# An attention block and a quantised feed-forward block on eight cores: reordering TensorE's work at the seam of two blocks, and four more load buffers for the absolute sums

## The chip, the cores and the metric

The kernel runs on all 8 cores of one Trainium2 chip. Each core takes 4 of the 32 sequences (8192 rows of 1024) and works alone. The metric is the device time in microseconds of the slowest core.

## The reference, cut to what matters

```
x = x + _layernorm(_attn(_layernorm(x), ...))
x = x + _layernorm(_ffn(_layernorm(x), w1, w2))

def _attn(x, lambda_log, gamma, W_in, b_in, W_out, b_out):      # D = 1024, L = 2048
    u = einsum('bld,ed->ble', x, W_in) + b_in
    h[t] = exp(lambda_log) * h[t-1] + gamma * u[t]               # a scan over the 2048 steps
    return einsum('bld,ed->ble', h, W_out) + b_out + x

def _quant_weight(w):
    s = clip(mean(abs(w)), EPS)
    return clip(round(w / s), -1, 1) * s
def _quant_act(x):
    scale = 127 / clip(max(abs(x), axis=-1), EPS)
    return clip(round(x * scale), -128, 127) / scale
def _ffn(x, w1, w2):                                             # 1024 -> 4096 -> 1024
    return bitlinear(gelu(bitlinear(x, w1)), w2)                 # both operands quantised
```

The scale of a weight needs the mean of its absolute values over all 4 M elements before one of them can be made ternary.

## The kernel before, in words

The program has two stages, and each engine runs its own list of instructions, written out by hand and tied to the others by semaphores. A wait holds all that stands behind it on the same engine.

**Stage one** handles the rows in 16 blocks (`NBLK`) of 512 rows, 4 tiles of 128 rows each (`TPB`). For a tile, VectorE takes mean and variance (`stats1`, L829 to L843), GpSimd makes the reciprocal deviation (`stats1`, L341), ScalarE normalises in place (`ln1`, L1304), TensorE transposes in two halves into the PSUM tiles `pst` (`transposes`, L670) and ScalarE moves each half to `lnT` (`evac`, L1309). For a block, TensorE makes 8 W_in groups of 8 matmuls each (L705 to L715), in two PSUM buffers `psu`; ScalarE scales each group into one of two buffers `gu` (`gamma_u`, L1318); VectorE scans it into `yT` (`scan`, L845). Group c of TensorE waits for `gamma_u` c-2, and `gamma_u` c waits for `scan` c-2. Then come 4 W_out tiles of 16 matmuls (`w_out`, L683), each behind the transposes of one tile of the next block (L723 to L726). The result leaves PSUM `psa` by VectorE below tile 40 and by ScalarE from there on (`attn_out`, L879 and L1341), and is stored to DRAM from ScalarE's queue (`store_ao`, L1347).

Beside this runs the preparation of w1 and w2, in 32 chunks of 512 KB each. ScalarE loads each chunk from its own queue into one of `NA` = 3 buffers (`abs_load`, L1326) and sums its absolute values (`abs_sum`, L1336). The load for chunk c+3 is issued when chunk c has been summed. w1 takes tiles 0 to 15 (8 chunks a block, blocks 0 to 3), w2 tiles 16 to 39 (5 or 6 a block). VectorE adds the sums up (L937), and in blocks 4 and 10 makes the scale. Then SyncE loads the chunks again and VectorE turns them ternary in two instructions (`ternary`, L859, at L872 and L875): w1 in tiles 18 to 41 (5 or 6 chunks a block), w2 in tiles 42 to 59 (7 a block).

GpSimd's queue loads the next rows of x: in a block b its list is `stats1` of the three remaining tiles of block b+1, then `load_x` for the four tiles of block b+2 (each once its buffer was transposed, L357), then `stats1` of the first of these.

VectorE's list for a block b (L931 to L966): a first quarter of the ternary chunks, `stats1` of the second tile of block b+1, four scans, `stats1` of its third, four scans, `stats1` of its fourth, then the other ternary chunks in between the `attn_out`, and `stats1` of the first tile of block b+2 ahead of the last `attn_out`. ScalarE's list is at L1369 to L1426.

**Stage two** (from L816) does the feed-forward block in 32 pairs of tiles: `w1` (L728) in fp8, gelu, quantisation, transposes by DMA, and the w2 product in a seven-product form that needs differences of quarters of w2 (`build_t1`, L1137, 4 instructions in a row).

Of the kernel before, what the change touches and what calls it, by code (L numbers as in the profile page):

```python
# [20 lines left out]
def build_program(NB=4, L=2048, D=1024, H=4096):  # L21
# [39 lines left out]
    NA, NW, NS2 = 3, 5, 3  # L61
    NBO = 40
# [16 lines left out]
    with es:  # L79
# [152 lines left out]
        abs_ld = [S(f"abs_ld{i}") for i in range(NA)]  # L232
# [95 lines left out]


        @blk.gpsimd  # L330
        def _(g):
# [34 lines left out]
            for b in range(NBLK - 1):  # L366
                n1 = TPB * (b + 1)
                n2 = TPB * (b + 2)
                stats1(n1 + 1)
                stats1(n1 + 2)  # L370
                stats1(n1 + 3)
                if b + 2 < NBLK:
                    for tt in range(TPB):
                        load_x(n2 + tt)
                    stats1(n2)

# [292 lines left out]
        def _(t):  # L669
# [13 lines left out]
            def w_out(b, tt):  # L683
                ta = TPB * b + tt
                if ta >= 2:
                    evicted(t, ta - 2)
                mm = None
                for k in range(DT):
# [4 lines left out]
                    for hf in range(2):  # L693
# [3 lines left out]
                                      start=(k == 0), stop=(k == DT - 1))  # L697
                mm.then_inc(s_a)

            t.wait_ge(id_ld, 16)  # L700
            for tt in range(TPB):
                transposes(tt)
            for b in range(NBLK):
                t.wait_ge(s_lte, 2 * TPB * (b + 1))
                for k in range(DT):  # L705
                    c = DT * b + k
                    if b == 0:
                        t.wait_ge(s_wic, k + 1)
                    if c >= 2:
                        t.wait_ge(s_gu, c - 1)  # L710
                    mm = None
                    for j in range(DT):
                        mm = t.matmul(psu[c % 2][:], winT4[:, k, j, :], lnT3[:, j, :],  # L713
                                      start=(j == 0), stop=(j == DT - 1))
                    mm.then_inc(s_u)  # L715
                    if k == 3 and b in SUMB:
                        t.wait_ge(s_red, SUMB.index(b) + 1)
                        t.matmul(pst[0][:, 0:1], ones[:],
                                 rsum[:, SUMB.index(b):SUMB.index(b) + 1],
                                 start=True, stop=True).then_inc(s_sum)  # L720
# [107 lines left out]
        def _(v):  # L828
# [16 lines left out]
            def scan(b, k):  # L845
                c = DT * b + k
                v.wait_ge(s_gu, c + 1)
                if b >= 1:
                    v.wait_ge(s_y, c - DT + 1)
                init = 0.0 if b % SEGB == 0 else yT3[:, k, TA - 1:TA]  # L850
# [66 lines left out]
            for k in range(4):  # L917
                scan(0, k)
            stats1(TPB)
            for k in range(4, DT):  # L920
                scan(0, k)
                w_out_copy(2 * (k - 4))
# [8 lines left out]
            for b in range(1, NBLK - 1):  # L931
# [8 lines left out]
                first = 0 if b in SUMB else len(todo) // 4  # L940
                ternaries(todo[:first])
                stats1(n1 + 1)
                for k in range(4):
                    scan(b, k)
                stats1(n1 + 2)
                scan(b, 4)
# [5 lines left out]
                stats1(n1 + 3)  # L952
                if TPB * b < NBO:
                    rest = todo[first:]
                    q = [len(rest) * i // 4 for i in range(5)]
# [7 lines left out]
                else:  # L963
                    ternaries(todo[first:])
                    if b + 2 < NBLK:
                        stats1(n2)  # L966
# [170 lines left out]
            def build_t1():  # L1137
                v.wait_ge(s_u, DT * NBLK)
                v.wait_ge(s_tern, 2 * NCH)
                for c in range(3):  # L1140
                    w2_sum(tw1_3, b12, b11, c)
                w2_sum(tw1_3, b12, b11, 3).then_inc(s_tw)
# [21 lines left out]
            v.wait_ge(s_cst, 1)  # L1164
            resid(0)
            scan(NBLK - 1, 0)
            scan(NBLK - 1, 1)
            resid(1)
            for k in range(2, DT):
                scan(NBLK - 1, k)  # L1170
# [28 lines left out]
            build_t1()  # L1199
# [96 lines left out]
        def _(a):  # L1296
# [29 lines left out]
            def abs_load(c):  # L1326
                if c < NA:
                    a.wait_ge(s_wod if c % 2 == 0 else s_woc, c // 2 + 1)
                else:
                    a.wait_ge(s_abs, c - NA + 1)  # L1330
                src = w1_d if c < NCH else w2_d
                cc = c % NCH
                a.dma_start(stg[c % NA][:], src[:, 1024 * cc:1024 * (cc + 1)]
                            ).then_inc(abs_ld[c % NA], 16)

            def abs_sum(c):  # L1336
                a.wait_ge(abs_ld[c % NA], 16 * (c // NA + 1))
# [290 lines left out]
```

## Time and profile before

| | |
|---|---|
| median of 3 runs | 2336.87 us (2336.62 to 2341.55) |
| the profiled execution's own time | 2332.09 us |
| its span on the slowest core, 2 | 2330.6 us |
| spans of the eight cores | 2299.5 to 2330.6 us |
| TensorE busy in the span | 2238.2 us (96%) |
| VectorE, ScalarE, GpSimd busy | 73%, 50%, 26% |
| HBM read, written | 189.35 MB, 67.11 MB |

Stage one ends near 641 us of the span, stage two fills the rest. TensorE's busy line of the page, in tenths of forty slices of 58 us, reads `6889998999989999999999999999999999999997`. The engine's granted clock, in the same slices, is `8977799999999999999999999999999999999999`. So all that is not full lies in the first quarter, in stage one. A share of busy time over the whole span says little here; the stretches of stage one have to be read one by one.

### The profile page before, as it was taken

What the parts mean: (1) busy time and instruction counts of PE and PEld (TensorE: products, weight loads), DVE (VectorE), ACT (ScalarE), POOL (GpSimd) and SP (SyncE); (2) the same over time, 40 slices, a digit from 0 to 9 for tenths busy, and PEclk for the clock granted to TensorE, in tenths of its full rate; (3) what the DMA queues carried; (4) which work ended last, traced back from release to release, by engine and by line L of the source; (5) the groups of instructions that cost most, each with busy time, mean ns of one, the idle gap of its engine ahead of it and who ended that gap; (6) DMA issues with size and microseconds to landing.
All of it is one profiled execution on the core that took longest, in us unless ns stands there. A gap on an engine that the chain in (4) does not pass through costs nothing.

```text
span 2330.6 us, 33522 instructions; the slowest of 8 cores (2299.5 to 2330.6 us)
## 1 busy us (share of the span) xinstructions
PE 2238.2 (96%) x10260; PEld 1223.4 (52%) x10260; DVE 1698.9 (73%) x2408; ACT 1167.6 (50%) x1119; POOL 596.1 (26%) x1117
## 2 busy tenths in 40 slices
PE   6889998999989999999999999999999999999997
PEld 4667877878734444444444444444444444444443
DVE  5445787988889876777777767777777677777753
ACT  5555555655554445554454455544544555445442
POOL 2112232433312222222222222222323222222211
PEclk8977799999999999999999999999999999999999
DMA  9764777676443445455444454556555666655533
GB/s 294 232 213 147 220 267 245 235 270 226 172 109 82 118 107 128 100 115 123 107 100 118 108 128 100 115 121 127 118 136 124 147 137 133 139 127 118 127 75 71
DMA packets 404849, 342.54 MB, mean 147 GB/s; under 512 B 341824, under 2 KB 341952, under 8 KB 404672
## 3 DMA queue, kind: packets, MB, share of 16 engines
q1 hardware_dynamic: 346928, 131.10, 26.6%
q0 software_dynamic: 39024, 142.10, 20.2%
q10 hardware_dynamic: 18720, 67.20, 8.7%
q8 instruction: 85, 1.39, 0.2%
q14 instruction: 92, 0.75, 0.1%
HBM read 189.35 MB, written 67.11 MB: 110 GB/s over the span
## 4 chain that ended last, share of the span: by engine, by line
PE 82%; DMA 8%; DVE 3%; issue 3%; ACT 3%; ACTq 1%; SPq 0%; POOL 0%; DVEq 0%; POOLq 0%
PE psh L737 37%; PE psB L746 18%; PE psA L746 14%; PE psu L713 7%; PE psa L694 3%; DMA stg<-w1T 2%; DMA aoscr<-ao 1%; DMA stg<-w2T 1%; DMA stg<-woutT 1%; PE psh L746 1%; ACT stg L1338 1%; PE pst L679 1%; DMA wst<-w2T 1%; ACT gu L1323 1%; DMA xr<-x 1%
## 5 line engine op out<-in xcount | busy, mean ns | idle before, releaser
L737 PE MATMUL psh<-w1q,qdT 128*128 128x512 fp8e4 x4096 | 893.8, 381 | 9.0 <-ACT hb L1448 5.8
L737 PEld LDWEIGHTS psh<-w1q,qdT 128*128 128x128 f16 x4096 | 400.8, 98 | 497.1 <-issue 16.6
L1448 ACT ACTIVATE hb<-psh,zerov,g 128x1024 f32<-128x1024 f32 x256 | 307.9, 1203 | 495.8 <-PE psh L737 495.8
L713 PE MATMUL psu<-lnT,winTr 128*128 128x512 f32 x1024 | 268.1, 424 | 53.5 <-ACT gu L1323 50.3
L1033 DVE TENSOR_REDUCE mxh<-hb 128x1 f32<-128x1024 f32 x256 | 304.9, 1211 | 13.5 <-ACT hb L1448 10.7
L1455 ACT ACTIVATE hb<-hb,magic,a 128x2048 f16<-128x2048 f32 x128 | 267.3, 2089 | 37.6 <-DVE a L1053 34.6
L713 PEld LDWEIGHTS psu<-lnT,winTr 128*128 128x128 f32 x1024 | 211.4, 209 | 107.0 <-issue 61.9
L694 PE MATMUL psa<-woutTr,yT 128*128 128x512 f32 x1024 | 259.0, 408 | 0.0
L746 PE MATMUL psA<-w2q,a 128*128 128x512 fp8e4 x1024 | 231.1, 379 | 0.0
L746 PE MATMUL psB<-tw,a 128*128 128x512 fp8e4 x960 | 217.0, 379 | 0.0
L694 PEld LDWEIGHTS psa<-woutTr,yT 128*128 128x128 f32 x1024 | 196.9, 197 | 37.3
L416 POOL TENSOR_TENSOR gsq<-g 128x2 f32<-128x2 f32 x31 | 31.7, 1024 | 617.6 <-DVE mvf L1119 617.6
L1001 DVE TENSOR_REDUCE mx<-R 128x1 f32<-128x1024 f32 x64 | 77.8, 1216 | 121.6 <-ACT R L1431 121.4
L1323 ACT ACTIVATE gu<-psu,gbv,vecst 128x512 f32<-128x512 f32 x128 | 98.9, 777 | 131.9 <-PE psu L713 88.3
L746 PEld LDWEIGHTS psA<-w2q,a 128*128 128x128 f16 x1024 | 100.0, 98 | 121.0
L851 DVE TENSOR_TENSOR_SCAN yT<-lamx,yT,gu 128x512 fp32r<-128x512 f32 x96 | 119.5, 1275 | 54.9 <-ACT gu L1323 54.3
L746 PEld LDWEIGHTS psB<-tw,a 128*128 128x128 f16 x960 | 93.7, 98 | 113.5
L1465 ACT COPY psB<-psA 128x512 f32<-128x512 f32 x30 | 17.1, 570 | 267.6 <-PE psA L746 267.6
L392 POOL TENSOR_SCALAR nm<-mv 128x1 f32<-128x1 f32 x64 | 15.7, 246 | 396.0 <-DVE mv L997 396.0
L345 POOL TENSOR_SCALAR ve<-mv 128x1 f32<-128x1 f32 x64 | 38.9, 607 | 298.3 <-DVE mv L843 298.3
L746 PE MATMUL psB<-w2q,s 128*128 128x512 fp8e4 x480 | 108.5, 379 | 1.1 <-DVE w2q L1133 1.1
L746 PE MATMUL psB<-tw,s 128*128 128x512 fp8e4 x480 | 108.5, 379 | 0.0
(135 smaller groups left out, 2769.2 us busy)
## 6 DMA issues: line engine op xcount, KB each, us to landing
aoscr<-ao ACTq DMA_DIRECT2D x64, 512.0 KB, 9.4
y<-R POOLq DMA_DIRECT2D x63, 512.0 KB, 5.2
ab<-aoscr POOLq DMA_DIRECT2D x62, 512.0 KB, 4.7
R<-x POOLq DMA_DIRECT2D x62, 512.0 KB, 5.6
xr<-x POOLq DMA_DIRECT2D x60, 512.0 KB, 10.5
stg<-w1T SPq DMA_DIRECT2D x32, 512.0 KB, 10.4
stg<-w1T ACTq DMA_DIRECT2D x32, 512.0 KB, 7.1
stg<-w2T ACTq DMA_DIRECT2D x32, 512.0 KB, 12.0
```

The source lines that it names most:

```text
L345: g.tensor_scalar(ve1[:, i:i + 1], mv1[:, 2 * i + 1:2 * i + 2], EPS, None, op0=ALU.add).then_inc(s_pm)
L416: g.tensor_tensor(gsq[:], gg, gg, op=ALU.mult).then_inc(s_pm)
L694: mm = t.matmul(psa[ta % 2][:, 512 * hf:512 * (hf + 1)], yT3[:, k, 128 * tt:128 * (tt + 1)], woutT3[:, k, 512 * hf:512 * (hf + 1)], start= ...
L713: mm = t.matmul(psu[c % 2][:], winT4[:, k, j, :], lnT3[:, j, :], start=(j == 0), stop=(j == DT - 1))
L737: mm = t.matmul(psh[q % 2][:, 512 * hf:512 * (hf + 1)], qdT3[ta % 2][:, j, :], w1q3[:, j, 1024 * c + 512 * hf:1024 * c + 512 * (hf + 1)], ...
L746: mm = t.matmul(bank, act[:, k, :], wt[:, k, :], start=(first and k == 0), stop=(k == KH - 1), skip_group_check=True)
L851: v.tensor_tensor_scan(yT3[:, k, :], lamx[:, k:k + 1].to_broadcast([128, TA]), gu[c % 2][:], init, op0=ALU.mult, op1=ALU.add).then_inc(s_y)
L1001: v.tensor_reduce(mx3[:, t % 4:t % 4 + 1], R[t % 8][:], axis=AX.X, op=ALU.max, apply_absolute_value=True).then_inc(s_mx3)
L1033: v.tensor_reduce(mxh[:, m + c:m + c + 1], hb[t % 2][:, 1024 * c:1024 * (c + 1)], axis=AX.X, op=ALU.max, apply_absolute_value=True).then_i ...
L1323: a.activation(gu[c % 2][:], psu[c % 2][:], AF.Identity, bias=gbv[:, k:k + 1], scale=vecs[:, DT + k:DT + k + 1]).then_inc(s_gu)
L1448: a.activation(hb[t % 2][:, 1024 * c:1024 * (c + 1)], psh[q % 2][:], AF.Gelu, bias=zerov[:], scale=g3[:, t % 4:t % 4 + 1]).then_inc(s_gel)
L1455: a.activation(y16(t, hf), hb[t % 2][:, 2048 * hf:2048 * (hf + 1)], AF.Identity, bias=magic[:], scale=a4[:, t % 2:t % 2 + 1]).then_inc(s_y16)
```

## The change

It touches the order of four engines' lists and the buffers of the absolute sums; the arithmetic stays.

- TensorE: of the next block's W_in groups, 0 and 1 move ahead of W_out tile 3; W_out tiles 0 and 1 are cut in halves of 8 matmuls, and the four transposes of the next block stand ahead of the four halves.
- VectorE: the first scan of a block also waits for the last W_out tile of the block before; `stats1` of the first and second tile of block b+2 both stand in block b, the first ahead of `attn_out` 2, the second ahead of `attn_out` 3; a sixth of the ternary chunks, not a quarter, stands ahead of the scans. In block 0 six scans come ahead of the copies of W_out. In block 15 three scans come ahead of the first `resid`. `build_t1` is cut in four and spread.
- GpSimd: its `stats1` follow the same order.
- ScalarE: the absolute sums move behind the `evac`, and `gamma_u` 0 and 1 of the next block stand in between them; in stage two `round4(1, 1)` goes behind `gelu(2, 0)`.
- The absolute sums' loads: seven buffers, the three of before and the last four slots of the W_in staging buffer, `wi_stg`. That memory is also where w1 goes in ternary form (`w1q`), so a slot is given out up to three tiles ahead of the chunk that overwrites it, and VectorE waits there for the sum.

```diff
+    WI0 = 4
+    for c in range(2 * NCH):
+        tile = c // 2 if c < NCH else spread(c - NCH, ABS2)
+        free = list(range(NA)) + [NA + k - WI0 for k in range(WI0, 8)
+                                  if tile <= spread(4 * k, TERN1) - 3]
+        slot = min(free, key=lambda i: (last_use.get(i, -1), i))
...
# tensor
+            w_in(0, 0)
+            w_in(0, 1)
             for b in range(NBLK):
+                for k in range(2, DT):
+                    w_in(b, k)
...
-                for tt in range(TPB):
-                    if b + 1 < NBLK:
-                        transposes(TPB * (b + 1) + tt)
-                    w_out(b, tt)
+                if b + 1 < NBLK:
+                    transposes(n1)
+                    w_out(b, 0, lower)
+                    transposes(n1 + 1)
+                    w_out(b, 0, upper)
+                    transposes(n1 + 2)
+                    w_out(b, 1, lower)
+                    transposes(n1 + 3)
+                    w_out(b, 1, upper)
+                    w_out(b, 2, whole)
+                    w_in(b + 1, 0)
+                    w_in(b + 1, 1)
+                    w_out(b, 3, whole)
# vector
+                    if k == 0:
+                        v.wait_ge(s_a, TPB * b)
...
+                    if q % 4 == 0 and q // 4 >= WI0:
+                        v.wait_ge(s_abs, abs_last[NA + q // 4 - WI0] + 1)
...
-                first = 0 if b in SUMB else len(todo) // 4
+                first = 0 if b in SUMB else len(todo) // 6
                 ternaries(todo[:first])
-                stats1(n1 + 1)
-                for k in range(4):
-                    scan(b, k)
+                scan(b, 0)
+                scan(b, 1)
+                if b == 1:
+                    stats1(n1 + 1)
+                scan(b, 2)
                 stats1(n1 + 2)
+                scan(b, 3)
...
+                for i in range(2):
+                    ternaries(rest[q[i]:q[i + 1]])
+                    if TPB * b < NBO:
+                        attn_out(TPB * b + i)
+                ternaries(rest[q[2]:q[3]])
+                if b + 2 < NBLK:
+                    stats1(n2)
                 if TPB * b < NBO:
-                    for i in range(3):
-                        ternaries(rest[q[i]:q[i + 1]])
-                        attn_out(TPB * b + i)
-                    ternaries(rest[q[3]:])
-                    if b + 2 < NBLK:
-                        stats1(n2)
+                    attn_out(TPB * b + 2)
+                ternaries(rest[q[3]:])
+                if b + 2 < NBLK:
+                    stats1(n2 + 1)
+                if TPB * b < NBO:
                     attn_out(TPB * b + 3)
...
# vector, stage two
+            build_t1(0)
             max_h(1, 0)
+            build_t1(1)
             max_h(1, 1)
             quant4(0, 0)
+            build_t1(2)
...
-            build_t1()
+            build_t1(3)
# scalar, blocks 0 to 14
-                gamma_u(b, 0)
+                abs_sums(ch[cut[0]:cut[1]])
+                gamma_u(b, 2)
                 if b >= 1:
                     store_ao(n0 - 1)
-                gamma_u(b, 1)
-                abs_sums(ch[cut[0]:cut[1]])
-                gamma_u(b, 2)
                 gamma_u(b, 3)
...
                 evac(n1)
                 ln1(n1 + 2)
+                evac(n1 + 1)
+                ln1(n1 + 3)
                 evict(n0)
-                evac(n1 + 1)
-                abs_sums(ch[cut[2]:cut[3]])
+                evac(n1 + 2)
                 store_ao(n0)
-                ln1(n1 + 3)
-                abs_sums(ch[cut[3]:cut[4]])
+                abs_sums(ch[cut[1]:cut[2]])
+                evac(n1 + 3)
                 evict(n0 + 1)
-                evac(n1 + 2)
+                abs_sums(ch[cut[2]:cut[4]])
                 store_ao(n0 + 1)
+                evict(n0 + 2)
                 abs_sums(ch[cut[4]:cut[5]])
-                evict(n0 + 2)
-                evac(n1 + 3)
+                gamma_u(b + 1, 0)
                 store_ao(n0 + 2)
                 abs_sums(ch[cut[5]:cut[6]])
+                gamma_u(b + 1, 1)
                 abs_sums(ch[cut[6]:cut[7]])
                 evict(n0 + 3)
```

## Rows read from the trace of the kernel before

**Rows 1.** Waits, whole span: who waited for whom, us in total, times, longest.
```profile
PE psu L713 <- ACT gu L1323: 50.3, 18, 7.3
...
ACT stg L1338 <- DMA stg<-w1T: 30.5, 10, 4.9
...
ACT stg L1338 <- DMA stg<-w2T: 19.7, 3, 9.2
...
PE psh L737 <- ACT hb L1448: 5.8, 2, 3.6
```

**Rows 2.** Busy time by stretch, core 2: length, engines (instructions), clock, DMA share, GB/s.
```profile
core 2: us, PE busy (x) PEld busy (x) DVE busy (x) ACT busy (x) POOL busy (x), PEclk, DMA share, GB/s
45.50:97.10 51.60, 39.24 (x163) 31.20 (x162) 23.65 (x32) 28.44 (x40) 10.35 (x22) 0.87 0.79 246
97.10:227.90 130.80, 116.14 (x484) 96.21 (x482) 62.05 (x77) 74.20 (x106) 26.26 (x49) 0.81 0.61 189
227.90:422.50 194.60, 177.61 (x803) 146.54 (x802) 149.67 (x171) 110.46 (x154) 57.48 (x80) 0.90 0.75 248
422.50:558.10 135.60, 132.66 (x644) 110.64 (x643) 118.04 (x141) 80.72 (x102) 55.54 (x65) 0.99 0.63 230
558.10:627.40 69.30, 66.03 (x322) 54.57 (x321) 57.73 (x66) 37.30 (x46) 25.57 (x28) 1.00 0.53 190
525.50:558.10 32.60, 32.60 (x163) 27.36 (x162) 29.51 (x35) 19.65 (x24) 13.49 (x16) 1.00 0.56 210
701.00:1500.00 799.00, 797.73 (x3683) 360.17 (x3684) 612.50 (x909) 382.33 (x303) 190.90 (x398) 1.00 0.47 111
```

**Rows 3.** Timeline of ScalarE and TensorE, seam of blocks 1 and 2.
```profile
122.59 1.15 ACT L1338 ACTIVATE stg<-stg,zerov 128x1024 f32<-128x1024 f32 x1 [2.44 <-DMA stg<-w1T]
...
124.40 0.78 ACT L1323 ACTIVATE gu<-psu,gbv,vecst 128x512 f32<-128x512 f32 x1 [0.57 <-ACT stg L1338]
...
125.32 5.01 PE L713 MATMUL psu<-lnT,winTr 128*128 128x512 f32 x12 [6.53 <-ACT gu L1323]
```

**Rows 4.** Chain of work that ended last: start, us, what.
```profile
183.94 1.05 PE pst L679 x8
184.99 4.20 PE psa L694 x16
...
511.04 14.51 PE psu L713 x64
```

**Rows 5.** Timeline of TensorE, block 1.
```profile
83.50 13.60 PE L713 MATMUL psu<-lnT,winTr 128*128 128x512 f32 x48 [6.74 <-ACT gu L1323]
```

**Rows 6.** Groups of VectorE's instructions, 311.8 to 347 us, shapes apart.
```profile
L851 DVE TENSOR_TENSOR_SCAN yT<-lamx,yT,gu 128x512 fp32r<-128x512 f32 x9 | 11.1, 1273 | 1.2 <-ACT gu L1323 1.2
L875 DVE SCALAR_TENSOR_TENSOR w1q<-stg,nthr,w1q 128x1024 fp8e4<-128x1024 f32 x6 | 7.7, 1285 | 0.6
L885 DVE TENSOR_TENSOR ao<-psa,wst 128x1024 f32<-128x1024 f32 x4 | 4.9, 1222 | 1.2 <-PE psa L694 1.2
L872 DVE TENSOR_SCALAR w1q<-stg,thr 128x1024 fp8e4<-128x1024 f32 x6 | 4.5, 746 | 0.0
L837 DVE BATCH_NORM_STATS2 bn<-xr 128x6 f32<-128x512 f32 x4 | 2.7, 678 | 0.0
```

**Rows 7.** Timeline, block 7: transposes begin, x loads issued, the statistics of that load.
```profile
346.89 1.03 PE L679 MATMUL pst<-identt,xr 128*128 128x128 f32 x8
...
354.19 1.35 POOL L359 DMA_DIRECT2D xr<-x  x2 [0.23 <-issue]
...
364.85 0.69 DVE L837 BATCH_NORM_STATS2 bn<-xr 128x6 f32<-128x512 f32 x1 [0.79 <-DMA xr<-x]
```

**Rows 8.** Line L359 (x loads), issue to landing: in blocks 7, 9 and 12.
```profile
DMA to landing us min/median/max: 10.5/16.8/17.9
...
DMA to landing us min/median/max: 8.7/10.7/11.8
...
DMA to landing us min/median/max: 7.1/8.2/8.9
```

**Rows 9.** Busy time by stretch on core 5, of the other die.
```profile
97.10:227.90 130.80, 112.81 (x524) 93.16 (x523) 67.35 (x83) 79.50 (x115) 31.26 (x54) 0.92 0.61 193
```

More of the change, by code:

```diff
@@ L681, in transposes, with w_out @@
                     mm.then_inc(s_tp)
-            def w_out(b, tt):
+            def w_out(b, tt, ks):
                 ta = TPB * b + tt
-                if ta >= 2:
+                if ta >= 2 and ks[0] == 0:
                     evicted(t, ta - 2)
                 mm = None
-                for k in range(DT):
+                for k in ks:
                     if tt == 0:
@@ L702, in _ @@
                 transposes(tt)
+            w_in(0, 0)
+            w_in(0, 1)
             for b in range(NBLK):
[L704 to L720, printed above, removed]
+                n1 = TPB * (b + 1)
+                for k in range(2, DT):
+                    w_in(b, k)
                 if b in SUMB:
                     t.wait_ge(s_sc, SUMB.index(b) + 1)
-                for tt in range(TPB):
-                    if b + 1 < NBLK:
-                        transposes(TPB * (b + 1) + tt)
-                    w_out(b, tt)
+                if b + 1 < NBLK:
[11 more added lines that the diff above has]
+                    w_out(b, 3, whole)
+                else:
+                    for tt in range(TPB):
+                        w_out(b, tt, whole)
             def w1(ta):
@@ L915, in ternaries @@
                     ternary(q)
-            for k in range(4):
+            for k in range(6):
                 scan(0, k)
             stats1(TPB)
-            for k in range(4, DT):
-                scan(0, k)
-                w_out_copy(2 * (k - 4))
+            w_out_copy(0)
+            scan(0, 6)
+            w_out_copy(2)
+            scan(0, 7)
+            w_out_copy(4)
+            w_out_copy(6)
             stats1(TPB + 1)
@@ L1135, in w2_sum, with build_t1 @@
                                        saturate=False)
[L1137 to L1142, printed above, removed]
+            def build_t1(c):
+                if c == 0:
+                    v.wait_ge(s_u, DT * NBLK)
+                    v.wait_ge(s_tern, 2 * NCH)
+                part = w2_sum(tw1_3, b12, b11, c)
+                if c == 3:
+                    part.then_inc(s_tw)
             def build_t2():
@@ L1164, in _ @@
             v.wait_ge(s_cst, 1)
+            for k in range(3):
+                scan(NBLK - 1, k)
             resid(0)
-            scan(NBLK - 1, 0)
-            scan(NBLK - 1, 1)
+            for k in range(3, 6):
+                scan(NBLK - 1, k)
             resid(1)
-            for k in range(2, DT):
-                scan(NBLK - 1, k)
+            scan(NBLK - 1, 6)
+            scan(NBLK - 1, 7)
             r2_of(0)
@@ L1364, in abs_sums @@
                     abs_sum(c)
-                for c in chunks:
-                    if c + NA < 2 * NCH:
-                        abs_load(c + NA)
+                for c in range(2 * NCH):
+                    if abs_prev[c] in chunks:
+                        abs_load(c)
             for b in range(NBLK - 1):
@@ L1489, in ln4_last @@
                                  bias=B4[:, j:j + 1], scale=A4[:, j:j + 1]).then_inc(s_t4)
-            gamma_u(NBLK - 1, 0)
+            gamma_u(NBLK - 1, 2)
             store_ao(NT - 5)
-            for k in range(1, DT):
+            for k in range(3, DT):
                 gamma_u(NBLK - 1, k)
@@ L1523, in _ @@
             round4(1, 0)
-            round4(1, 1)
             for p in range(1, NP - 1):
@@ L1529, in _ @@
                 gelu(cur, 0)
+                if p == 1:
+                    round4(1, 1)
                 gelu(cur, 1)
```

100 lines of the change are left out of this document (74 added, 26 removed).

## The prediction, as made before the change was run

> **What bounds the kernel now.** I read the waits first. TensorE stands 50.3 us waiting for `gamma_u`, in 18 waits, and ScalarE stands 30.5 and 19.7 us waiting for the chunks of w1 and w2 that it is to sum [rows 1]. Everything else that TensorE waits for is small. The stretches say where this lies [rows 2]; I cut them at T0, the end of a block's last W_in group. Blocks 2 to 4 take 130.8 us, of which TensorE is idle 14.7; blocks 5 to 9 take 194.6, with 17 idle; blocks 10 to 13 take 135.6, with 2.9 idle; block 12 to 13 alone shows a full engine, 32.6 of 32.6 us. Stage two is full (797.7 of 799 us), so no gain is left there. The timeline of a seam shows the mechanism [rows 3]: ScalarE waits for a load, sums, only then does `gamma_u` 0 and 1, and TensorE has waited 6.53 us for them. The chain of work runs through the same load: with three buffers it is issued some three sums ahead of its use, near the end of the block before. VectorE is not idle by choice either: in a block with ternary work it is busy 29.5 of 32.6 us [rows 2].
>
> The clock matters. In blocks 2 to 4 it was 0.81, in stage two 1.00 [rows 2]. A W_out tile with its transposes took 4.20 + 1.05 us at the low clock [rows 4], so a block is at best 4 x 5.25 + 4 x 4.20 = 37.8 us there, against 32.6 at full clock.
>
> **The change, part by part.** All is against the profiled execution, 2332.1 us; the median of the runs is 4.8 us above it, and I add that at the end.
>
> *Seven buffers, absolute sums moved.* A load is now issued seven sums ahead, most of a block, against landings of some 12 us, so ScalarE's wait goes wherever all seven are given out (through tile 27) and shrinks as they fall to three (from tile 37). The DMA queues have room: share 0.61 in blocks 2 to 4. What is late next in blocks 2 to 4? ScalarE: a block has 8 `gamma_u` of 0.78, and with 8 sums, 8 `evac`, 4 `ln1` and its DMA issues its work comes to some 32 us, which I read from 74.2 us busy over three blocks (24.7 a block) plus 12 issues and as many semaphore hops of about half a us each. That is under 37.8, so at the low clock TensorE's matmuls are the bound: 3 x 37.8 = 113.4 against 130.8, **-17.4**. At full clock it would be about 34 a block, ScalarE's own pace.
>
> *Block 1.* Its idle of 12.4 us [rows 2] holds one wait of 6.74 [rows 5] for the first sums, whose loads compete with all the others at a share of 0.79. Seven loads in flight bring the same bytes no sooner, but only the sums ahead of `gamma_u` 2 matter now, which TensorE needs two groups later. I take **-9**, bounds 0 and -12.4. Block 0: six scans no longer stand behind the W_out copies, which still gate W_out itself: **-1**, bounds -4 and +1.
>
> *W_in 0 and 1 ahead of W_out 3.* TensorE does the same matmuls; halves cost nothing but order. The move gives `gamma_u` 0 and 1 the length of W_out 3 as cover, 18.1 / 4 less transposes, 3.65 us. But `scan` 0 now waits for W_out 3, because it overwrites `yT`, and W_in 4 needs `gamma_u` 2, which needs `scan` 0. Before, TensorE had four W_in groups (7.25 us, half of the 14.51 in [rows 4]) between the end of W_out 3 and W_in 4; now it has two, 3.63 us. Of this, `attn_out` 3, `scan` 0 and `gamma_u` 2 with hops take 1.2 + 1.3 + 1.0 = 3.5 [rows 3, 6]: just enough, if VectorE is free at that moment. One `stats1` (two L837/L838 of 0.68 and an aggregate, 1.6 us) has moved away from there, to pay for it.
>
> *`stats1` of two tiles of block b+2 moved forward on VectorE, in order.* This is what I expect to be late next. From T0 VectorE ends its scans and the last `stats1` at +4.1, then in a block of w1's ternary work does three chunks (2.03 us each [rows 6], 2.1 with hops) and two `attn_out` and stands at `stats1(n2)` at about +14.3. The x load for it was issued 7.3 us after the transposes of the block began [rows 7], behind GpSimd's own `stats1`, and landed 10.7 us later in block 9, 16.8 in block 7 [rows 8]. In the kernel before, VectorE came to it at +17.2, and still waited 0.79 us [rows 7]. Now it waits until 7.3 + L, L being the landing, and behind it are queued `attn_out` 2, two chunks, `stats1`, `attn_out` 3, `scan` 0: the chain to the next T0 is 7.3 + L + 1.6 + 1.2 + 4.2 + 1.6 + 1.2 + 1.2 + 0.9 + 7.25 = 26.4 + L. With L = 10, just below block 9's, as a block of 36 us moves fewer bytes a second than its 34 did, that is 36.4 us. So blocks 5 to 9: one at the low clock, 37.8, and four of 36.4 = 183.4 against 194.6, **-11.2**. In blocks 10 to 13 (no `attn_out` on VectorE) the same chain is 6.6 + L + 1.6 + 4.2 + 1.6 + 2.1 + 1.2 + 0.9 + 7.25 = 25.4 + L, with block 12's 8.2 us 33.6; I take 34 as block 10 is heavier: 136 against 135.6, **+0.4**. GpSimd's list only follows VectorE's, its queue's loads stand where they stood; ScalarE's `store_ao` are issued between the same `attn_out`, and SyncE's loads are paced by the ternary chunks.
>
> *The new wait of a ternary chunk* for the sum that last used its memory: the slot was given out at least three tiles before, so **0**; if a sum were late, one chunk of 2.1 us would stand, four times in all.
>
> *Blocks 14 and 15 and the start of stage two.* Idle is 3.3 of 69.3 us [rows 2]. The scans now come ahead of the first `resid`, but the second `resid` ends up ahead of scans 6 and 7 and can delay W_out 0 and the first quantisation by up to 2.4 us. I take **-1.5**, bounds -3.3 and +2.4. `build_t1` in four pieces and `round4(1, 1)` behind `gelu(2, 0)` aim at the two waits of 5.8 us together [rows 1]; the pieces ahead of the last maxima delay `scale4(1)` by about what the swap saves. **0**, bounds -5.8 and +3.
>
> Sum: -17.4 - 9 - 1 - 11.2 + 0.4 - 1.5 = -39.7, so 2292.4 for an execution like the profiled one, and 2336.9 - 39.7 = **2297** as a median.
>
> **The rivals.**
> *A, all of the cover arrives.* The x loads land in time, because ScalarE's loads are no longer bunched with them. For it: the DMA share is 0.61 to 0.75 [rows 2]. Against: 16.8 us in block 7. Then blocks 6 to 9 go at VectorE's own work, 33.5 us (the same chain with +14.3 in place of 7.3 + L is 33.4), and 10 to 13 at 32.6: another 4 x 2.9 + 4 x 1.4 = 17 us, 2280.
>
> *B, the clock.* With TensorE's waits gone the granted clock stays at 0.81 through the rest of stage one. For it: core 2 had 0.81 with 116.1 us busy of 130.8, core 5 of the other die 0.92 with fewer busy [rows 2, 9]. Against: block 12 was full at 1.00 [rows 2]. Price: nine blocks, 6 to 14, at 37.8 instead of 4 x 36.4 + 4 x 34 + 32.6 = 314.2, so +26: 2323. The Trainium skill (TensorE: Matmul & The Clock Gate, Part 1) speaks of a peak-current limiter that takes a whole die to 13/16 clock once three of its cores run dense matmuls, and holds it while the load lasts; by that rule every block of stage one would be at this rival's price. The trace agrees with it in the value, 0.81, and on one die only, but not in the stretch of stage two, where all cores are full at 1.00.
>
> *C, slower: VectorE's scan stands behind the x loads.* The loads' landing time grows with the traffic that the freed engines press together. At L = 16.8 as in block 7, blocks 5 to 9 take 43.2 us each and 10 to 13 take 42.2: 216 + 168.8 against 330.2, +54.6, less the 28.9 gained elsewhere: +25.7, 2363 as a median. It decides from 9L + 233.6 = 359, L = 13.9 us on average. For it: block 7's median was 16.8 [rows 8]. Against: block 9's was 10.7, and L falls as a block gets longer, so that it corrects itself.
>
> *D, the wait is only moved.* ScalarE still waits for chunks, because not buffers but bytes in flight are short. Blocks 1 to 4 then keep their time and the sum is -13; with some of C the time would be anywhere from 2320 to 2337. Against: a share of 0.61 where the waits were longest.
>
> **How the numbers follow.** Forecast 0.51, A 0.18, B 0.12, C 0.09, D 0.10. Under 0.2% (4.7 us) cannot be told from no change. Half of D is within that: faster 0.86, same 0.05, slower 0.09. The range goes to A with half of the bounds of blocks 0, 1 and 15 below it, 2272, and to just above B, 2324; C and half of D are left out.
>
> **What the profile would show.** Right: no wait of ScalarE for the chunks in blocks 2 to 7; blocks 2 to 4 at some 37.8 us where the clock is 0.81 and 34 where it is 1.00; a new wait of VectorE at L837 for x, of some 3 us a block in blocks 5 to 9, and TensorE waiting for `gamma_u` behind it. Wrong: L837 does not wait (A), the low clock reaches beyond block 5 (B), L837 waits 6 us or more a block (C), L1338 still waits for DMA (D).

## The result, and the profile after

The change took 2326.94 us in the median of five executions (2323.97 to 2330.77), against 2336.87 for the kernel before; the ratio is 0.9955, with a 95% interval of 0.9937 to 0.9972. The forecast was 2297 in a range of 2272 to 2324: the sign held, the size did not, and the time lies above the range. The profiled execution took 2323.97 us, its span 2322.4 on core 4. Some executions of every kernel run in a slower state, in which cores of a die show a lower clock; the times of the experiments below are medians of the other, fast ones, and the ratios compare these alone.

First the waits of core 4 from 20 to 650 us (who waited for whom, us in total, times, longest):

```profile
ACT xr L1375 <- POOL nb L375: 45.2, 17, 5.5
...
PE pst L708 <- ACT lnT L1382: 23.6, 11, 3.9
DVE bn L888 <- DMA xr<-x: 22.3, 6, 9.6
...
PE psu L741 <- ACT gu L1392: 16.5, 8, 4.1
...
ACT stg L1411 <- DMA stg<-w2T: 6.1, 3, 3.8
...
ACT stg L1411 <- DMA stg<-w1T: 4.3, 2, 3.6
```

The large waits of [rows 1] are mostly gone: TensorE for `gamma_u` fell from 50.3 to 16.5 us, ScalarE for the chunks of w1 from 30.5 to 4.3, for those of w2 from 19.7 to 6.1. In their place TensorE waits 23.6 us for `lnT`, in its transposes, and ScalarE waits 45.2 us for GpSimd in `ln1`. Before, ScalarE waited 14.2 us for GpSimd there, and TensorE 3.5 us for `lnT`. VectorE's waits for x grew too, from 4.8 us to 22.3; more on them below.

The same stretches as in [rows 2], cut again where the transposes for the next block begin (from block 1 on, that is the end of a block's last W_in group):

```profile
core 4: us, PE busy (x) PEld busy (x) DVE busy (x) ACT busy (x) POOL busy (x), PEclk, DMA share, GB/s
47.60:95.26 47.66, 40.28 (x160) 32.76 (x161) 20.34 (x28) 28.51 (x40) 10.14 (x22) 0.82 0.96 306
95.26:199.64 104.38, 104.38 (x483) 87.47 (x482) 61.02 (x77) 73.61 (x106) 25.89 (x48) 0.92 0.79 238
199.64:385.01 185.37, 177.57 (x801) 145.97 (x800) 149.55 (x171) 110.07 (x154) 53.26 (x80) 0.91 0.81 249
385.01:544.84 159.83, 145.51 (x643) 119.39 (x642) 118.62 (x141) 81.83 (x102) 55.94 (x64) 0.89 0.57 195
544.84:621.14 76.30, 69.72 (x322) 57.01 (x320) 55.86 (x62) 37.89 (x46) 22.64 (x25) 0.95 0.48 173
```

Block 1 takes 47.7 us, blocks 2 to 4 take 104.4 with TensorE full, blocks 5 to 9 take 185.4. So at the end of block 9 the kernel stands at 385.0 us; the forecast's terms put it at 383.9 (422.5 less 38.6). From there most is lost again: blocks 10 to 13 take 159.8 us instead of 135.6, and TensorE is idle 14.3 of them where it was idle 2.9 (the other 12.8 us are the same matmuls at a mean clock of 0.89, where it was 0.99); blocks 14 and 15 take 76.3 instead of 69.3.

The timeline of core 4 from T0 of block 12, which is the start of block 13, shows the main reason (start, us, engine, line, instruction, and in brackets the idle time before it and who ended it):

```profile
506.03 1.03 PE L708 MATMUL pst<-identt,xr 128*128 128x128 f32 x8
...
508.75 1.04 PE L708 MATMUL pst<-identt,xr 128*128 128x128 f32 x8
...
509.86 0.21 DVE L894 BATCH_NORM_AGGREGATE mv<-bn 128x2 f32<-128x12 f32 x1 [0.17 <-DVE bn L889]
...
510.24 0.63 POOL L367 TENSOR_SCALAR ve<-mv 128x1 f32<-128x1 f32 x1 [7.75 <-DVE mv L894]
...
511.02 1.86 POOL L371 TENSOR_TENSOR rstd<-ve,mhalf 128x1 f32<-128x1 f32 x1
...
513.05 1.31 POOL L375 TENSOR_SCALAR nb<-mv,rstd 128x1 f32<-128x1 f32 x1 [0.17 <-POOL rstd L371]
...
514.46 1.24 ACT L1375 ACTIVATE xr<-xr,nb,rstd 128x1024 f32<-128x1024 f32 x1 [3.74 <-POOL nb L375]
...
515.61 1.10 ACT L1417 ACTIVATE ao<-psa,zerov 128x1024 f32<-128x1024 f32 x1
...
516.61 0.68 ACT L1382 ACTIVATE lnT<-pst,zerov 128x512 fp32r<-128x512 f32 x1
...
517.43 1.94 PE L708 MATMUL pst<-identt,xr 128*128 128x128 f32 x8 [3.06 <-ACT lnT L1382]
519.02 7.84 PE L723 MATMUL psa<-woutTr,yT 128*128 128x512 f32 x24
```

Read it from the bottom up. The transposes of the next block's fourth tile need `evac` of its third, since `pst` must be free. On ScalarE `evac` 2 stands, as before, behind `ln1` 3 and an `evict` (`attn_out` on ScalarE, from tile 40 on). `ln1` 3 waits for GpSimd, GpSimd for the last `stats1` on VectorE, and that ended 4.0 us after T0, as it stands behind scan 7. From there to the transposes it is 7.4 us. The kernel before had these statistics at the same place, 4.1 us after T0, but from there 9.5 us until they were due, as its own timeline at the same place says (core 2):

```profile
525.39 1.03 PE L679 MATMUL pst<-identt,xr 128*128 128x128 f32 x8
...
529.23 0.21 DVE L843 BATCH_NORM_AGGREGATE mv<-bn 128x2 f32<-128x12 f32 x1 [0.17 <-DVE bn L838]
...
538.95 1.03 PE L679 MATMUL pst<-identt,xr 128*128 128x128 f32 x8
```

Its fourth transposes came 13.6 us after T0, with whole W_out tiles between them. With halves they are due at 8.3 (three times 2.72 us, as 506.03 to 508.75 shows, and a hop), and come at 11.4. Then the clock: after the wait it was granted at half for 5 us, so the 24 W_out matmuls took 7.84 us where 24 at full clock take 5.73.

```profile
517.43:522.50 5.07, 5.07 (x16) 4.39 (x17) 1.67 (x3) 1.82 (x3) 0.53 (x1) 0.50 1.01 360
```

From this T0 to the next it so takes 38.8 us: 32.6, the wait of 3.06, 2.1 for W_out and 0.9 for the transposes at the low clock. That is what comes at the ends of blocks 10 to 14, and so lengthens blocks 11 to 15, where ScalarE also empties `psa`; below tile 40 nothing stands between `ln1` 3 and `evac` 2, and the waits for `lnT` from 95 to 385 us are 3.4 us in four. That the halves made the statistics late is read from the two timelines; no run put the whole tiles back.

In block 11, the longest but for the first two with 44.7 us, a second wait comes on top. It is the one that the forecast counted on:

```profile
443.89 0.69 DVE L888 BATCH_NORM_STATS2 bn<-xr 128x6 f32<-128x512 f32 x1 [9.62 <-DMA xr<-x]
...
453.68 3.63 DVE L904 TENSOR_TENSOR_SCAN yT<-lamx,yT,gu 128x512 fp32r<-128x512 f32 x3
...
455.05 0.78 ACT L1392 ACTIVATE gu<-psu,gbv,vecst 128x512 f32<-128x512 f32 x1 [5.90 <-DVE yT L904]
...
455.97 10.41 PE L741 MATMUL psu<-lnT,winTr 128*128 128x512 f32 x32 [3.89 <-ACT gu L1392]
```

GpSimd issued that x load at 429.9 us, behind its share of the late statistics, and VectorE could use it only 14.0 us later, 22.3 us after T0. The scans stood behind it, and TensorE waited 3.9 us; the next 32 matmuls then took 10.4 us, where they take 7.3 at full clock.

At the start of the kernel the timeline of TensorE shows three more waits:

```profile
47.62 1.94 PE L708 MATMUL pst<-identt,xr 128*128 128x128 f32 x8 [6.24 <-ACT xr L1375]
...
62.10 1.65 PE L708 MATMUL pst<-identt,xr 128*128 128x128 f32 x8 [3.85 <-ACT lnT L1382]
...
86.22 9.20 PE L741 MATMUL psu<-lnT,winTr 128*128 128x512 f32 x32 [3.51 <-ACT gu L1392]
```

The W_in groups of block 0 end at 41.4 us, four earlier than before, since the scans no longer wait for the copies of W_out. But the first statistics of the next block now stand behind six scans and reach ScalarE 4.2 us later by way of GpSimd, so TensorE waits 6.2 us and the transposes begin at 47.6, where they began at 45.4.

### The profile page after: what moved, and what is told of

The parts are those of the page before. It is cut to its first block, busy times and chain, and to the rows that moved or that the text cites. A ratio compares the mean times of both kernels' runs of the same rounds, so it can differ in the third digit from the quotient of the medians.

```text
span 2322.4 us, 33541 instructions; the slowest of 8 cores (2301.5 to 2322.4 us)
## 1 busy us (share of the span) xinstructions
PE 2239.5 (96%) x10260; PEld 1226.7 (53%) x10260; DVE 1699.1 (73%) x2408; ACT 1169.8 (50%) x1119; POOL 592.9 (26%) x1117
## 3 DMA queue, kind: packets, MB, share of 16 engines
q1 hardware_dynamic: 346928, 131.10, 27.4%
## 4 chain that ended last, share of the span: by engine, by line
PE 84%; DVE 5%; DMA 4%; issue 3%; ACT 2%; POOL 1%; SPq 0%; DVEq 0%; ACTq 0%; POOLq 0%
PE psh L788 37%; PE psB L797 18%; PE psA L797 13%; PE psu L741 8%; PE psa L723 5%; PE pst L708 1%; PE psh L797 1%; DMA stg<-w2T 1%; DMA xr<-x 1%; DMA wi_stg<-winT 1%; DMA stg<-w1T 1%; DVE tw L1196 1%; ACT gu L1392 1%; POOL rstd L371 1%; DVE bn L888 1%
## 5 line engine op out<-in xcount | busy, mean ns | idle before, releaser
L741 PE MATMUL psu<-lnT,winTr 128*128 128x512 f32 x1024 | 264.9, 420 | 17.5 <-ACT gu L1392 16.5
L723 PE MATMUL psa<-woutTr,yT 128*128 128x512 f32 x1024 | 269.8, 417 | 0.9 <-DVE yT L904 0.9
L723 PEld LDWEIGHTS psa<-woutTr,yT 128*128 128x128 f32 x1024 | 201.7, 202 | 42.1 <-issue 1.7
L904 DVE TENSOR_TENSOR_SCAN yT<-lamx,yT,gu 128x512 fp32r<-128x512 f32 x96 | 119.9, 1276 | 32.7 <-ACT gu L1392 23.2
L367 POOL TENSOR_SCALAR ve<-mv 128x1 f32<-128x1 f32 x64 | 33.0, 516 | 358.2 <-DVE mv L894 358.2
L708 PE MATMUL pst<-identt,xr 128*128 128x128 f32 x512 | 73.1, 286 | 42.7 <-ACT lnT L1382 24.6
## 6 DMA issues: line engine op xcount, KB each, us to landing
aoscr<-ao ACTq DMA_DIRECT2D x64, 512.0 KB, 10.1
stg<-w1T SPq DMA_DIRECT2D x32, 512.0 KB, 11.4
```

What stands on the lines that cost most here:

```text
L708: mm = t.transpose(pst[hf][:, 128 * r:128 * (r + 1)], xr[ta % 4][:, 128 * k:128 * (k + 1)], ident[:])
L723: mm = t.matmul(psa[ta % 2][:, 512 * hf:512 * (hf + 1)], yT3[:, k, 128 * tt:128 * (tt + 1)], woutT3[:, k, 512 * hf:512 * (hf + 1)], start= ...
L904: v.tensor_tensor_scan(yT3[:, k, :], lamx[:, k:k + 1].to_broadcast([128, TA]), gu[c % 2][:], init, op0=ALU.mult, op1=ALU.add).then_inc(s_y)
```

## The experiments

Each ratio is to runs of the kernel before on the same chip, with its 95% interval. Four chips were used: the first four kernels ran on one, the next four on a second, the next three on a third, the last three on a fourth. A block is counted from T0 to T0, so a wait at T0 of block 10 falls into block 11.

**The last statistics early.** Theory: the late `stats1` of the fourth tile costs time at the ends of blocks 10 to 14.

```diff
-                scan(b, 6)
-                scan(b, 7)
                 stats1(n1 + 3)
+                scan(b, 6)
+                scan(b, 7)
```

> Theory S (statistics late): in blocks 10 to 14 ScalarE does ln1 of the fourth tile ahead of the evac of the third, and ln1 waits 3.7 us for GpSimd, which waits for VectorE's last stats1, behind scan 7. With stats1 two scans earlier, GpSimd is done some 2.5 to 4 us earlier: TensorE's five waits of 3.1 us at the transposes go, and with them the stretches at 0.5 clock behind them, and the x loads are issued earlier. Time 15 to 25 us under the changed kernel, near 2305. Theory K (clock): the idle goes, but the stretches at 0.81 grow by as much; time within 5 us of the changed kernel, 2322 or more.

Measured 2299.5 us, ratio 0.9878 [0.9850, 0.9906]. Its blocks 10 to 15 on core 4 take 33.7, 33.5, 32.8, 32.6, 32.8 and 33.3 us. Its timeline from the same T0:

```profile
463.32 1.03 PE L708 MATMUL pst<-identt,xr 128*128 128x128 f32 x8
463.53 0.21 DVE L894 BATCH_NORM_AGGREGATE mv<-bn 128x2 f32<-128x12 f32 x1 [0.17 <-DVE bn L889]
...
466.89 1.31 POOL L375 TENSOR_SCALAR nb<-mv,rstd 128x1 f32<-128x1 f32 x1 [0.17 <-POOL rstd L371]
...
471.44 1.04 PE L708 MATMUL pst<-identt,xr 128*128 128x128 f32 x8
...
472.23 5.73 PE L723 MATMUL psa<-woutTr,yT 128*128 128x512 f32 x24
```

The statistics end 0.4 us after T0 instead of 4.0; GpSimd is as slow as in the change (its three instructions end 4.5 us after them), and the transposes come at 8.1 with no wait. One move on VectorE removed wait and half clock together. GpSimd's list follows VectorE's, so the x loads go out earlier too, and VectorE's waits for x are gone on this core.

**`evac` first on ScalarE.** The same wait attacked from the other side.

```diff
-                ln1(n1 + 3)
-                evict(n0)
                 evac(n1 + 2)
+                ln1(n1 + 3)
+                evict(n0)
```

> Theory S: the evac of the third tile no longer stands behind ln1's wait and, from block 10, the 1.1 us of attn_out. The transposes of the fourth tile still need ln1, so TensorE's wait falls from 3.1 to 1 to 2 us rather than to nothing; 5 to 12 us under the changed kernel, near 2317. Theory K: as long as the changed kernel, within 5 us.

Measured 2320.5, 0.9955 [0.9931, 0.9979]. It helps less: W_out no longer waits behind late `evac`, but `ln1` 3 still comes late, and TensorE waits for that instead. The waits of core 4:

```profile
PE pst L708 <- ACT xr L1375: 22.6, 16, 6.2
```

(The longest, 6.2, is the one at the end of block 0, as in the change; no wait for `lnT` is left.)

**Buffers alone, order alone.** The seven buffers in the old order, and the new order with three buffers. The second one's edit, against the change:

```diff
-        free = list(range(NA)) + [NA + k - WI0 for k in range(WI0, 8)
-                                  if tile <= spread(4 * k, TERN1) - 3]
+        free = list(range(NA))
...
-                    if q % 4 == 0 and q // 4 >= WI0:
-                        v.wait_ge(s_abs, abs_last[NA + q // 4 - WI0] + 1)
```

> The kernel before with the seven buffers, in its old order. Theory S: blocks 1 to 8 lose ScalarE's waits for the chunks (50 us of waits in all), 20 to 30 us gained, and blocks 10 to 14 stay at 33 us each, since nothing of their order is touched: 2307 to 2317. Theory K: the stretches at 0.81 appear in every block without idle, 2 to 3 us each, 10 or more blocks: half of the gain or more is lost, 2320 to 2330.

> The changed kernel with three buffers. Theory S: the loss of 31 us in blocks 10 to 14 is all of the new order and stands here too, and the waits for the chunks remain in blocks 1 to 8, less the 3.65 us of W_out 3 that now cover each seam: 2340 to 2360, slower than before. Theory K: the idle in blocks 1 to 8 keeps the clock at 1.00 in more of stage one than in the changed kernel; blocks 10 to 14 go at 33 to 35 us and the time is 2325 to 2340.

Buffers alone: 2298.9, 0.9876 [0.9827, 0.9926]; the four behind it lie at 2287, 2288, 2309 and 2313 us. Order alone: 2355.9, 1.0126 [1.0097, 1.0156]. The two parts have opposite signs. With the old order and seven buffers core 6 shows, for blocks 2 to 4, 5 to 9 and 10 to 13:

```profile
93.30:191.70 98.40, 98.40 (x483) 82.04 (x482) 61.67 (x77) 74.09 (x106) 32.47 (x49) 1.00 0.79 252
191.70:362.00 170.30, 164.32 (x801) 136.21 (x800) 149.07 (x171) 110.44 (x154) 64.89 (x81) 1.00 0.79 272
362.00:493.10 131.10, 130.89 (x644) 109.58 (x643) 118.01 (x141) 80.65 (x102) 58.32 (x65) 1.00 0.67 237
```

TensorE is full in the first and the last. The new order with three buffers has both kinds of waits (core 5):

```profile
PE psu L740 <- ACT gu L1389: 54.1, 23, 5.6
ACT xr L1372 <- POOL nb L374: 46.1, 17, 5.5
ACT stg L1408 <- DMA stg<-w1T: 42.3, 11, 8.7
ACT stg L1408 <- DMA stg<-w2T: 37.3, 12, 6.9
...
PE pst L707 <- ACT lnT L1379: 23.8, 11, 3.9
```

**The change again, on the second chip**, as the base of the next three.

> The changed kernel, unchanged, on the chip and beside the runs of the kernel before that its variants here have. Both theories: ratio 0.990 to 0.998 to the kernel before. If the chip of the first measurement was special in its stretches at 0.81 (some 15 us in each block), they are one long stretch or none here; then theory S says blocks 10 to 14 still take 36 to 38 us each on a die without a low clock, by TensorE's waits of 3.1 us at the transposes, and theory K says 33 to 34 us.

Measured 2325.4, 0.9999 [0.9986, 1.0012]: here it gains nothing at all. (Where the result was measured it was 0.9955. The two profiles differ in their low clock, below; that this makes the difference was not shown.) On core 4 blocks 2 to 4 and blocks 12 to 14 read

```profile
89.00:202.80 113.80, 113.80 (x483) 95.99 (x482) 61.05 (x77) 74.36 (x106) 25.00 (x48) 0.81 0.69 222
457.30:570.00 112.70, 103.35 (x481) 85.98 (x480) 88.05 (x103) 60.15 (x72) 45.49 (x48) 0.95 0.54 192
```

The first is the forecast's 3 x 37.8 at clock 0.81 with a full engine. Blocks 11 to 15 take 37.5 to 38.1 us, each with the wait, of 3.05 to 3.19 us. On cores 1, 2 and 7, where VectorE waits 17 to 19 us for x from 380 to 560 us and not 9 as on core 4, blocks 11 and 12 take 38.4 to 38.8.

**The x load's statistics late.** The forecast's own step: VectorE waits for x in `stats1(n2)`. Moved behind `attn_out` 2 and the chunks, right ahead of `stats1(n2 + 1)`.

```diff
-                if b + 2 < NBLK:
-                    stats1(n2)
                 if TPB * b < NBO:
                     attn_out(TPB * b + 2)
                 ternaries(rest[q[3]:])
                 if b + 2 < NBLK:
+                    stats1(n2)
                     stats1(n2 + 1)
```

> The changed kernel with stats1 of the first tile of block b+2 right ahead of that of the second, after the last ternary chunks. If VectorE's wait for the x load is what blocks 10 to 13 lose (my forecast's chain 25.4 + L), they take 33 to 34 us and the time falls by 10 us or more. By theory S (the last stats1, behind scan 7) VectorE's waits at L888 nearly go, 20 us of them, but TensorE's five waits of 3.1 us at the transposes stay, and the time falls by 0 to 8 us.

> Both moves: stats1 of the fourth tile ahead of scan 6, that of the next block's first tile late. With the first move alone the x waits were already down to 4.4 us, so this is worth 0 to 5 us more than that: ratio 0.984 to 0.988. If the late statistics come too late for ln1 at the start of a block, it is worse by up to 5 us.

Alone 2326.1, 1.0010 [0.9994, 1.0027]. On core 6 its waits read

```profile
PE pst L708 <- ACT lnT L1381: 23.5, 11, 3.9
...
DVE bn L888 <- DMA xr<-x: 1.3, 2, 1.1
```

The wait for x is gone (it was 10.1 us on core 6 of the change, run again), and blocks 12 to 14 still take 37.6 each: on such a core the x loads did not set the time. The test is no cleaner than that, as on cores 0, 2, 5 and 7 of this profile VectorE still waits 9 to 15 us for x from 380 to 560 us. With the early statistics as well: 2302.6, 0.9897 [0.9876, 0.9919]. Beside the change on the same chip that is 22.8 us less, with the stretch of 0.81 on all cores in both profiles, and its blocks 11 to 15 on core 0 take 33.9, 33.0, 32.7, 32.8 and 33.5 us.

**Stage two undone**, on top of the early statistics: `build_t1` in one piece behind the maxima, `round4(1, 1)` in its old place.

```diff
-            build_t1(0)
             max_h(1, 0)
-            build_t1(1)
...
-            build_t1(3)
+            for c in range(4):
+                build_t1(c)
```

> Against e1_stats_early, with stage two in its old order: build_t1 in one piece and round4(1, 1) ahead of gelu(2, 0). I priced this part at 0 with bounds of 5.8 and -3. The stage after the first w1 matmul took 4.3 us less in the changed kernel's profile than before. If that was this part, this kernel takes 3 to 5 us more than e1 (ratio 0.989 to 0.990); if it was the core and its clock, it takes as long as e1.

2298.0, 0.9880 [0.9860, 0.9901], against 0.9897 with it and both moves on this chip, and 0.9878 with it on the first: worth nothing that shows in the times. The profiles are finer. From its first matmul to the end stage two takes 1682.6 to 1685.4 us on the eight cores, mean 1684.2, as in the old order with seven buffers run again (1684.2); with the change's order it takes 1681.2 to 1683.0 in the kernel with both moves, mean 1682.1. So the part is worth some 2 us.

**No chunk ahead of scan 0.** With early statistics the largest wait left in blocks 6 and 9 is at the seam (core 4):

```profile
350.02 0.74 DVE L927 TENSOR_SCALAR w1q<-stg,thr 128x1024 fp8e4<-128x1024 f32 x1
350.87 1.29 DVE L930 SCALAR_TENSOR_TENSOR w1q<-stg,nthr,w1q 128x1024 fp8e4<-128x1024 f32 x1
352.08 3.63 DVE L904 TENSOR_TENSOR_SCAN yT<-lamx,yT,gu 128x512 fp32r<-128x512 f32 x3
...
354.37 6.87 PE L741 MATMUL psu<-lnT,winTr 128*128 128x512 f32 x22 [2.84 <-ACT gu L1392]
```

The scan waits out a ternary chunk of 2.1 us, behind `attn_out` 3, and TensorE waits 2.84. So, where `attn_out` is VectorE's:

```diff
-                first = 0 if b in SUMB else len(todo) // 6
+                first = 0 if b in SUMB or TPB * b < NBO else len(todo) // 6
```

> e1 with no ternary chunk ahead of scan 0 where VectorE also does attn_out (blocks 6 and 9, those with six chunks, had one). In e1 the blocks 6 and 9 took 35.7 and 37.3 us on the undisturbed die, blocks 7 and 8 34.0 and 33.6: if the seam's cover of two W_in groups is used up by the chunk of 2.1 us ahead of scan 0, both come down to 34, and the time is 3 to 5 us under e1 (ratio 0.986). If they are long by their six chunks alone, VectorE's work being the bound, nothing moves (0.988).

2276.1, 0.9801 [0.9778, 0.9824]. Blocks 6 to 9 on core 6 take 33.7, 34.0, 33.6 and 33.9 us, against 35.7, 34.0, 33.6 and 37.3 on core 4 of the kernel with early statistics, both at a clock of 1.00. But block 10 now takes 37.3, where it took 33.7: the profile shows 1.8 us of gain, not the 23 between the medians on two chips.

**`evict` behind `evac`**, in the change alone, and then with the two other mends.

```diff
                 ln1(n1 + 3)
-                evict(n0)
                 evac(n1 + 2)
+                evict(n0)
```

> The changed kernel with ScalarE's attn_out (from tile 40) behind the evac of the third tile; ln1 stays where it is. By theory S the wait of TensorE at the transposes in blocks 10 to 14 is the sum of ln1's wait for GpSimd and of this 1.1 us: it falls from 3.1 to 2.0 us, and the blocks from 37.6 to about 36 us, or lower if the clock no longer falls: 5 to 10 us under the changed kernel, ratio 0.995 to 0.998. If ln1's wait alone decided, no change: 1.000.

> e9 with attn_out behind the evac as well. In e1 TensorE's waits at these transposes were already gone, so this adds nothing to e9, within 2 us; if the 1.1 us still helps the second half's transposes, 1 to 2 us less. Ratio 0.985 to 0.987, and the fastest of the kernels.

Alone 2310.7, 0.9935 [0.9912, 0.9959]: the `evict` of 1.1 us is one part of the chain of 7.4, TensorE's waits for `lnT` fall from 23.6 to 18.3 us, and blocks 11 to 14 on core 4 take 35.1 to 36.7. All mended 2280.9, 0.9810 [0.9791, 0.9830].

**Three of them side by side.** What stayed open was whether the last mends or the chip made 0.981 out of 0.988, and whether the order, once mended, is worth more than the buffers.

> The buffers alone (order of before), beside the two mended orders on one chip. If the new order is worth something once its wait is mended: this one is 10 us or more above the kernel with all mended. If the whole gain is the buffers': all three within 5 us. From the block lengths read (core 6: blocks 1 to 14 take 482.9 us here, 485.0 in the kernel with the statistics early), I expect about 0.988.

> The change with the last stats1 ahead of scan 6. If the chunk ahead of scan 0 costs (theory of the seam): 5 us or more above the kernel with all mended. If the difference seen between two chips (0.9878 and 0.981) was the clock's: the same within 3 us, and the profile of blocks 1 to 14 within 3 us, at a clock of 1.00.

> Statistics early, no chunk ahead of the scans in blocks 6 to 9, evict behind evac. Seam theory: 0.981 again, 15 us under the buffers alone. Clock theory: as near to the kernel with the statistics early as the block lengths say (within 3 us), about 0.986.

On one chip: buffers alone 2288.2, 0.9847 [0.9820, 0.9874]; early statistics 2283.4, 0.9835 [0.9801, 0.9869]; all mended 2281.3, 0.9806 [0.9786, 0.9826]. The last two are 2.1 us apart, so the other mends are worth nothing that shows, and most of the difference between the chips was not theirs: the first profile of the early statistics had the clock of 0.81 on six cores for some 150 us, this one on none. Whether the order, once mended, is worth more than the buffers stays open: it is ahead by 6.9 us in the medians, the intervals just overlap, and the profile of the buffers alone had the clock of 0.81 on two cores. By the ratios all mended is ahead of both the kernel before and the change (0.9955 and 0.9999).

## Why the prediction was right or wrong

Each term is set against core 4 of the change.

- **Blocks 2 to 4**: -17.4 forecast, -26.4 measured. The step (TensorE bound, 37.8 us at clock 0.81) was confirmed by the second chip, 37.9, 37.8 and 38.1. What was mis-sized is the clock, 0.92 here on average. So was the aside that ScalarE would set 34 us at full clock: TensorE was full at 32.8 with seven buffers alone. Nor are ScalarE's 32 us of work the sum of their terms, as 24.7 and 24 times half a us make 36.7, more than the whole block took.
- **Blocks 0 and 1**: -1 and -9 forecast, +2.1 and -3.9 measured, 8.2 us short together and the first outside its bounds. The prediction had the scans of block 0 no longer wait, which came (-4.0), but not what the statistics behind them would cost (the 6.2 us above). In block 1 TensorE's idle time fell only from 12.4 to 7.4 us, at a clock of 0.82. Half of what is left, 3.9 us, is the wait for `lnT` at the fourth tile, whose statistics stand there behind `attn_out` 0; the rest is a wait of 3.5 behind ScalarE's last waits for w1. The DMA share was 0.96, after 0.79 in [rows 2].
- **Blocks 5 to 9**: -11.2 forecast, -9.2 measured, a right number for a wrong reason. On core 4 VectorE waits for x only 1.5 us in two times from 95 to 385 us. On cores 2 and 6 such a wait, of 2.3 and 1.6 us in block 6, does go with a longer one of TensorE at the next seam, 3.7 and 3.1 us instead of the 1.7 to 2.0 of the others, but that is once, not 3 us a block. What those blocks lose is the clock (0.91) and a seam: `attn_out` 3 and then a ternary chunk stand ahead of scan 0. The forecast named that spot ("just enough, if VectorE is free at that moment") and put the cost elsewhere.
- **Blocks 10 to 13**: +0.4 forecast, +24.2 measured. **This is the step that failed.** It took the longest chain to be VectorE's x load, with "halves cost nothing but order", and never asked when the fourth tile's transposes become due once W_out is cut in halves, nor what stands ahead of `evac` 2 on ScalarE. That wait is 10.1 of the 14.3 us of idle time, and what follows it at half clock comes on top. Early statistics removed it: on the second chip blocks 11 to 14 fall from about 37.5 to 33 us each, and the time by 22.8 us with the x statistics also moved, by 27.4 with stage two undone. The x chain was not wrong everywhere: in block 11 of core 4, the core that set the time, it was the bound (3.9 us of wait, and half clock behind it). With the 22.3 us measured in place of 6.6 + L the forecast's own sum gives 41.2 us for it, and the slower 32 matmuls 3.2 more, against 44.7 measured. The load landed in 14.0 us, not 8.2, and was issued 1.7 us later than forecast, behind the late statistics.
- **Blocks 14, 15 and the start of stage two**: -1.5 forecast. Blocks 14 and 15 lost 7.0 us, by the same wait (3.19 and 3.11 us, with W_out at 7.33 and 7.34). The start of stage two came 2.4 us later after the last block (20.0 against 17.6), the forecast's bound.
- **Stage two and the new ternary wait**: 0 and 0. The first is worth some 2 us by the profiles with it undone, inside its bounds. The second shows in no list of waits of the change.

In the sum the forecast was 31.6 us too good for the profiled execution (2323.97 against 2292.4): 23.8 in blocks 10 to 13, 11.0 from there to the start of stage two, 1.1 before, and 4.4 came back in stage two (core 4 against core 2). The 1.1 is luck: the kernel gained 9.0 more than forecast in blocks 2 to 4, and 8.2 less in blocks 0 and 1 and 2.0 less in blocks 5 to 9. The unseen wait is most of the 31.6, by the 23 to 27 us that its removal gave (VectorE's waits for x shrink with it). Of the rivals, D was wrong where it can be seen (ScalarE's waits for chunks mostly went). A fits the x loads of blocks 5 to 9, nearly all of which landed in time. C came in one block. It leaned on a landing of 16.8 us in block 7, which is the median of four loads; the one that VectorE waited for took 10.7 (354.19 to 364.85 in [rows 7]). B came in part: the clock fell beyond block 5, 0.91 and 0.89 in the stretches above, some of it the half clock after TensorE's new waits, some of it 0.81.

## What to carry to other kernels

When a step is cut finer on one engine, work out again when each of its inputs falls due: every later piece comes earlier, here by 5 us, and what fed it with time to spare becomes the bound. List what stands ahead of each producer on its own queue, across all engines, not only on the engine that was reordered. A change in parts can hold a gain and a loss of the same size, so time the parts alone before trusting the sum.

## What the runs showed of the hardware

*The half clock after a short wait.* A wait of TensorE of some 3 us was mostly followed by a stretch at 0.50, the level of 1.2 GHz: the transposes took 1.94 us instead of 1.03 and W_out 7.84 instead of 5.73. So a wait can cost twice its length. The half clock does not always come: after a wait of 2.84 us in the kernel with early statistics the next 32 W_in matmuls took 9.14 us, after one of 2.85 us only 7.54. After one of 1.14 us they took 7.51.

*The clock of 0.81.* In the profiled execution of the change that the result is from, it came in stage one in stretches of 15 to 20 us, one in every block, on both dies. On the four chips of the experiments it mostly came as one stretch of some 150 us that begins in the first 80 us of the span, or not at all. The cores took it in pairs, 0 with 1, 2 with 3, and so on: all four pairs in the change on the second chip, only cores 0 and 1 in the change with `evict` behind `evac`, and three pairs in the first run of the early statistics. There, from 100 to 200 us, core 7 made 420 matmuls at 0.81 and core 4 of the same die 488 at 1.00. A block costs 37.9 us in it and 32.8 without, so a stretch is worth 20 us, more than most parts of this change. The kernel with all mended, profiled without one, reads on core 6 in blocks 2 to 4:

```profile
94.50:193.60 99.10, 98.74 (x483) 82.10 (x482) 59.81 (x77) 73.65 (x106) 30.32 (x48) 1.00 0.80 250
```

The Trainium skill (TensorE: Matmul & The Clock Gate, Part 1) has a limiter that takes a whole die to 13/16 once three of its cores run dense matmuls, and is held while the load lasts. The value agrees, 0.81. The extent does not, with cores 4 and 7 above, nor mostly the duration: in stage two of the kernel with all mended, on core 7, TensorE was busy 797.93 of 799 us at 1.00, and the measurement decides. Stage two is not free of it, though: in the profiled execution of the kernel without a chunk ahead, cores 0 and 1 stood at 0.81 from 700 to 1300 us with TensorE full. What calls the stretch up was not found, and no run here varied it.

*GpSimd's small instructions.* The one that makes `rstd` for 128 numbers took 0.57 us at its quickest in block 12 of before and 1.86 in the change. With the early statistics GpSimd's three took as long as in the change, so the mend did not come from there. What stretches them was not tried.
